# Graph network, message stage: one signal from TensorE for four tiles in place of two

## The diff under test

TensorE signals `s_msg` after the odd pairs only, one signal for two pairs, and the three places that count the semaphore are adapted: ScalarE's copy of an even pair waits for the signal of the odd pair behind it. The matmuls, the copies and the scatters themselves stay as they are.

```diff
+                QUADS0 = EP // QUAD
...
 def masks(t, r, first=False):
...
-                                dve.wait_ge(s_msg, n * PAIRS0)
+                                dve.wait_ge(s_msg, n * QUADS0)
...
 def message(n, r, g):
-                            act.wait_ge(s_msg, n * PAIRS0 + (PAIRS0 + g + 1))
+                            act.wait_ge(s_msg, n * QUADS0 + (QUADS0 + g // 2 + 1))
...
 def messages(n, r, g):
...
-                            last.then_inc(s_msg, 1)
+                            if g % 2:
+                                last.then_inc(s_msg, 1)
...
-                        pe.sem_inc(s_msg, PAIRS0)
+                        pe.sem_inc(s_msg, QUADS0)
```

## What the kernel has to compute

```python
def fctp_messages(x, e, W1, W2, W3, W4):
    xs, xv = _split(x, MUL0_N, MUL1_N)
    es, ev = _split(e, MUL0_E, MUL1_E)
    s1 = jnp.einsum('ea,eb,abc->ec', xs, es, W1) * (1.0 / np.sqrt(MUL0_N * MUL0_E))
    s2 = jnp.einsum('eai,ebi,abc->ec', xv, ev, W2) * (1.0 / (np.sqrt(3.0) * np.sqrt(MUL1_N * MUL1_E)))
    out_s = (s1 + s2) * inv_sqrt2
    v1 = jnp.einsum('ea,ebi,abc->eci', xs, ev, W3) * (1.0 / np.sqrt(MUL0_N * MUL1_E))
    v2 = jnp.einsum('eai,eb,abc->eci', xv, es, W4) * (1.0 / np.sqrt(MUL1_N * MUL0_E))
    out_v = (v1 + v2) * inv_sqrt2
    return jnp.concatenate([out_s, out_v.reshape(out_v.shape[0], -1)], axis=-1)
...
tp = fctp_messages(node_features[col], edge_attr_tensor, W1, W2, W3, W4)
messages = tp @ Wm + bm
agg = jax.ops.segment_sum(messages, row, num_segments=N_NODES)
```

## Where the time went without the edit

| what | value |
|---|---|
| median of 3 runs | 5104.52 us (5102.7 to 5106.51) |
| the profiled execution's own time | 5101.97 us |
| its span | 5100.3 us |
| VectorE busy over the span | 4100.8 us (80%) |
| TensorE matmul busy | 3813.2 us (75%) |
| GpSimd busy | 3046.9 us (60%) |
| ScalarE busy | 1174.2 us (23%) |
| ScalarE's copies of message pairs: busy / idle before them | 344.8 us / 1317.4 us |

### One profiled run, no edit

How to read it: one execution, slowest core, us unless ns; L and a number is a source line. 1 busy time by engine, 2 the same in 40 slices (tenths; PEclk the granted TensorE clock), 3 DMA queues, 4 the chain that set the end, 5 groups by cost and what they waited for, 6 DMA issues and landing times. The chain is left out here.

```text
span 5100.3 us, 115948 instructions
## 1 busy us (share of the span) xinstructions
PE 3813.2 (75%) x32521; PEld 2965.4 (58%) x32521; DVE 4100.8 (80%) x7506; ACT 1174.2 (23%) x3413; POOL 3046.9 (60%) x3249
## 2 busy tenths in 40 slices
PE   4677777777877778858999787777777677777675
PEld 3355555555555556648989465555555555555554
DVE  8799999999999999847777457777777777777775
ACT  1233333333333333320000221111111121111111
POOL 0477777777677677760000027777777777777774
PEclk8789888898898899979999798888888888887886
DMA  3444444444444444428888133333333333333332
GB/s 115 125 117 115 114 116 114 115 115 114 111 115 111 113 115 124 126 89 271 271 271 270 51 99 73 76 76 77 76 76 76 77 76 76 76 79 76 76 76 47
DMA packets 602396, 572.30 MB, mean 112 GB/s; under 512 B 183060, under 2 KB 491412, under 8 KB 602308
## 3 DMA queue, kind: packets, MB, share of 16 engines
q0 software_dynamic: 150528, 258.71, 18.8%
q1 hardware_dynamic: 414772, 227.28, 17.7%
q10 hardware_dynamic: 37008, 85.28, 5.3%
HBM read 412.44 MB, written 158.52 MB: 112 GB/s over the span
## 5 line engine op out<-in xcount | busy, mean ns | idle before, releaser
L1026 POOL DMA_INDIRECT messages<-stage,place x1568 | 1507.8, 962 | 615.9 <-issue 446.3
L2302 POOL DMA_INDIRECT q_fg<-f,q_index x1568 | 1483.9, 946 | 538.2 <-issue 398.0
L1328 PEld LDWEIGHTS ps_m<-by_attr,turned 128*128 128x128 f32 x6272 | 1023.3, 213 | 219.4 <-issue 136.7
L1328 PE MATMUL ps_m<-by_attr,turned 128*128 128x160 f32 x6272 | 1124.9, 337 | 10.4 <-DVE by_attr L1118 6.4
L2537 PE MATMUL q_ps_w<-q_wfc,q_hidden 64*128 64x192 f32 x3136 | 422.1, 396 | 512.5 <-DVE q_prod L2357 507.1
L2550 PE MATMUL q_ps_m<-q_prod,q_onehot_sh 128*32 128x160 f32 x12544 | 654.1, 362 | 54.2 <-DVE q_sums L2371 53.2
L1237 ACT COPY stage<-ps_m 128x320 f32<-128x320 f32 x784 | 344.8, 441 | 1317.4 <-PE ps_m L1328 1316.4
L2537 PEld LDWEIGHTS q_ps_w<-q_wfc,q_hidden 64*128 64x128 f32 x3136 | 307.0, 226 | 560.5 <-DVE q_prod L2357 516.4
L2550 PEld LDWEIGHTS q_ps_m<-q_prod,q_onehot_sh 128*32 128x32 f32 x12544 | 434.0, 130 | 235.9 <-DVE q_sums L2371 135.8
L1118 DVE STREAM_TRANSPOSE by_attr<-by_node 128x2048 f32<-128x2048 f32 (+1 forms) x294 | 547.9, 1915 | 2.7 <-ACT by_node L1212 2.7
L1490 PE MATMUL ps_g<-rows_in,local 128*128 128x161 f32 x3328 | 466.3, 301 | 87.8 <-DVE local L1450 87.8
(11 more groups left out here) (247 smaller groups left out, 4169.3 us busy)
## 6 DMA issues: line engine op xcount, KB each, us to landing
nat<-in_edge_attr SPq DMA_DIRECT2D x392, 256.0 KB
rows_in<-messages ACTq DMA_DIRECT2D x208, 324.0 KB, 3.5
rows_in<-messages SPq DMA_DIRECT2D x208, 324.0 KB, 3.4
messages<-stage,place POOLq DMA_INDIRECT x1568
q_fg<-f,q_index POOLq DMA_INDIRECT x1568
messages<-zeros ACTq DMA_DIRECT2D x49, 324.0 KB, 2.2
q_a<-in_edge_attr SPq DMA_DIRECT2D x196, 64.0 KB, 2.1
xw<-in_x SPq DMA_DIRECT2D x98, 80.0 KB
```

What stands on the lines that cost most here:

```text
L1026: nc.gpsimd.indirect_dma_start(out=msgs, out_offset=bass.IndirectOffsetOnAxis(ap=place[:, r, k:k + 1], axis=0), in_=stage[:, r, k, :], in_ ...
L1328: last = nc.tensor.matmul(ps_m[g % BANKS][:, k % 2 * D0:k % 2 * D0 + D0], turned[:, r, half, k * P:(k + 1) * P], by_attr[:, r, k, :, half] ...
L2302: nc.gpsimd.indirect_dma_start(out=fg[:, i, place_of(v), :], out_offset=None, in_=f_tab, in_offset=bass.IndirectOffsetOnAxis(ap=index[:, i ...
```

## A guess before measuring

VectorE bounds the message stage at 21.8 us an epoch and hides TensorE's 18.0 + 3.3 = 21.3 us; the last 14 epochs, at GpSimd's 20.3 us, lose some; about 6 us in sum gives 5110 us, range 5100 to 5190.

## On the chip

Change in run time: +4.4%.

| | before | after |
|---|---|---|
| median, 8 runs each | 5104.9 us | 5321.9 us |
| ratio to before, 95% interval | | 1.0436 [1.0417, 1.0456] |
| profiled execution, span | 5100.3 us | 5312.4 us |

What follows compares the result with a forecast made beforehand.

Steps and rivals of the forecast that it cites:

- VectorE sets the pace: Message stage before the change: VectorE busy 187 of 200 us, epoch 21.8 us from 147 scatters in 200 us.
- the removed signals are worth nothing: Message stage: four semaphore signals fewer an epoch, gain nothing.
- steps a, b and c would wait longer: Inside TensorE's epoch: ScalarE copies come later, a by about 0.8 us, b and c each about 1.25, 3.3 in all.
- The giving back: Head of TensorE's epoch: without idle there, the first two pairs may take 2.5 us in place of 4.07.
- the last 14 epochs: Epochs without `places`: GpSimd's pace 20.3 us, a 21 us TensorE epoch costs up to 0.7 us each, some 7 to 10.
- The sum: TensorE's epoch in the message stage: 18.0 us plus 3.3 us of waits, 21.3 us, just under 21.8.
- The rival: New gaps inside TensorE's epoch slow the clock, 1.56 us each; two make 22.9 us, 5235 us total; any slower end 0.43.
- VectorE hardly waiting: Message stage: VectorE should hardly wait, as `turned` and `by_node` are double-buffered; no size given.

Runs made afterwards that it cites:

- two halves of one edit: Against the kernel before, only pair 2 signalled late, with pair 3: 5102.23 us; only pairs 0, 4 and 6 signalled late, each with the odd pair behind: 5102.86 us.

## Review

### Why the prediction was wrong

**Main cause.** The joint signal delays three ScalarE copies that TensorE's steps a, b and c wait for, and TensorE's matmuls after those gaps run in part at the lower clock; the two together make its epoch, 23.5 us in the mean, longer than VectorE's 21.5. The lower clock is what turns the wait into a loss: with the gaps filled by matmuls that nobody reads, all waits kept, the kernel took 5101.72 us, and without the filling 5321.9. With ScalarE's order changed so that the copies stand ahead of the even pairs, signals still one for two pairs, it took 5097.22 us, as the kernel before (5097.05 on the same chip).

**What held.** The forecast said that VectorE sets the pace before the change, that the removed signals are worth nothing, and that steps a, b and c would wait longer by about 0.8, 1.25 and 1.25 us. The waits ahead of them are 0.82, 1.99 and 1.57 us, where they had been none, 0.88 and, in this row of the kernel before, 0.45:

```profile
835.62 0.70 PE L1298 MATMUL ps_y<-w_xy,xt 64*128 64x256 f32 x2 [0.45 <-ACT by_node L1212]
```

So they grew by 0.82, 1.11 and 1.12 us. The forecast summed TensorE's epoch to 21.3 us, less up to 1.56 that the group at the head gives back by running at the higher clock, so 19.7 us. An epoch of the changed kernel that stays at the higher clock takes 19.32 us. The giving back held as well: the group of 16 matmuls at the head was slow (over 2.8 us) in 77 of 95 epochs before the change and in 1 after it.

That the waits without the clock would cost about 6 us came out near, 4.7 us with the gaps filled (ratio 1.0008 [0.9999, 1.0018], hardly clear of the noise), but in part by luck. The forecast put all of it into the last 14 epochs, through a TensorE epoch of 21 us over GpSimd's 20.3. With the gaps filled TensorE's epochs there mostly took 19.3 us, under that pace.

**The step that failed.** The sum took every group of matmuls behind the new gaps at the higher clock. It called the resulting epoch just short enough to stay under VectorE's, and kept the clock's fall as a rival, with 5235 us. In the changed kernel the group of 16 matmuls behind step a was slow (over 2.8 us) in 53 of 95 epochs, the one behind step b in 78 and the one behind step c in 84. The mean epoch came to 23.5 us in place of 19.3, and the granted clock of the stage to 0.81 against 0.90. The idle time that left the head took the low clock with it into the epoch, and there it came up to three times.

The forecast had a row that bore on this: before the change, a 2.61 us gap ahead of the epoch's first matmuls was followed by a group of 4.07 us in place of 2.51. But a reading of that trace by the size of single gaps would not have decided it. Of the head gaps before the change, the 7 of 0.79 to 2.07 us were all followed by a group of 2.51 or 2.52 us and the 76 of 2.11 us and more by a slow one, and behind the 0.88 us gap ahead of step b no group was slow. In the changed kernel the gaps are 0.82, 1.99 and 1.57 us, and slow groups follow all three. That it is their coming together in one epoch which makes the difference is not shown by itself: with the 1.99 us gap as the only longer one the group behind it was still slow in 51 of 95 epochs.

The Trainium skill, page "TensorE: Matmul & The Clock Gate", section "A second HAM failure mode: psum-queue depth-cycling", describes a bf16 kernel in which frequent short idle times between groups of matmuls make the clock swing between its two levels. This trace agrees, with fp32 matmuls: groups of 16 change between 2.51 and 4.64 us with gaps of 0.8 to 2.0 us between them.

**The rival was mis-sized.** The rival, that the new gaps slow the clock behind them, was right in kind. It set an epoch of 22.9 us against a pace of VectorE of 21.8, 1.1 us in each of 84 epochs. The mean epoch was 23.5 us and the pace 21.5, so those epochs lost 2.1 us each, 175.0 us in all. The 22.9 took 1.56 us for each of two gaps; slow groups took up to 4.64 us, 2.13 more than at the higher clock, the steps beside them slowed down too (1.22 us where 0.69 is usual), and 54 of 95 epochs had three slow groups. The 21.8 came from 147 scatters in one stretch of 200 us; other stretches of the same trace have up to 151.

**VectorE.** The forecast had VectorE hardly waiting, as its inputs are double-buffered. Two buffers only let TensorE fall behind once; with an epoch longer in the mean, VectorE waited 132.3 us for TensorE between 300 and 1800 us, where it had waited 2.3.

**The last 14 epochs.** The rival gave them 2.6 us each; they lost 2.2 us each, 31 of the 206 us by which the last scatter moved.

### What to carry to other kernels

When a change moves an engine's idle time from one place to another, price TensorE's work behind each new gap at both levels of the clock and see whether the slower sum still fits, rather than at the best alone. Slow groups behind one gap in the trace before are reason enough, even if other gaps of the size in question left the clock up there: 2.07 us did so before the change, 0.82 us did not always after it. Delays that fit under another engine's pace one by one may not do so together: two halves of one edit cost 5.2 and 5.8 us, and both 217 us, as one slow group in an epoch fits under VectorE's 21.5 us (20.9) and two or three (24.3) do not. Where signals are thinned out, look at what stands behind the waiting instruction in program order; here putting those copies first took the whole loss away.

### What the runs showed of the hardware

TensorE's granted clock has two levels, 1.2 and 2.4 GHz. In the changed kernel it was 0.50 of full speed between 1018.70 and 1023.20 us, inside a group of 16 fp32 matmuls that took 4.64 us, and 1.00 between 1316.20 and 1318.70 us, inside one that took 2.51 us. Between these two durations lie groups in which the level changed.

A gap of 1.57 or 1.99 us inside an otherwise busy stretch was followed by groups of up to 4.64 us in place of 2.51, but not every time: in one of two neighbouring epochs of the changed kernel with the same gaps every group took 2.51 us. The counts of slow groups (over 2.8 us) in 95 epochs of each kernel:

| kernel | head | behind step a | behind step b | behind step c |
|---|---|---|---|---|
| before | 77 | 6 | 0 | 0 |
| one signal for two pairs | 1 | 53 | 78 | 84 |
| the same, gaps filled | 26 | 21 | 0 | 0 |
| only pair 2 late | 34 | 0 | 51 | 7 |
| pairs 0, 4 and 6 late | 28 | 36 | 0 | 53 |

The stage's mean clock was 0.81 with the three gaps, 0.96 with them filled, and 0.90 before. The higher clock alone did not make the kernel faster than before: at 0.96 it took 5101.72 us (5097.05 before, on that chip), since VectorE still set the pace, busy 1404.10 us of 1500 where it had been 1404.87.
